# Recurrent cell's gates computed token by token, with split operands and the biases inside the weights

### What is the reference?

```python
x = x + jnp.tanh(g_xattn[0]) * _L0_xattn_ref(_layernorm(x), ctx_768, ...)   # 8 heads, 8 batches
x = x + jnp.tanh(g_ffn[0])   * _L0_ffn_ref(_layernorm(x), ...)              # recurrent over the 8 batches
x = x + jnp.tanh(g_xattn[1]) * _L1_xattn_ref(ctx_768, _layernorm(x), ...)   # own batch
x = x + jnp.tanh(g_ffn[1])   * _L1_ffn_ref(_layernorm(x), ...)              # 32 experts, own batch

def _L0_ffn_ref(x, wf, uf, bf, wi, ui, bi, wc, uc, bc, wo, uo, bo, in_c):
    def step(c, xt):
        ft = sigmoid(xt @ wf.T + c @ uf.T + bf)
        it = sigmoid(xt @ wi.T + c @ ui.T + bi)
        gt = tanh(xt @ wc.T + c @ uc.T + bc)
        return ft * c + it * gt, None
    c_final, _ = lax.scan(step, c0, x)                 # c0 is in_c for every token
    return tanh(x @ wo.T + c_final @ uo.T + bo)
```

### What was edited?

The gates are now computed with tokens on the partitions. Job `xc` transposes the normalised x and the cell into one bank; ScalarE takes a high part of it and VectorE a low part (`xc`). These are stationary, 128x100, and the weights, split the same way into `Wg`, are streamed: 512 columns for f and i together (`gfi`), 256 for `gc`, three products for each of four blocks. The biases become the last row of the x weights: the last channel of the normalised x is set to a constant, and GpSimd subtracts the row that it displaced from all the others. GpSimd and ScalarE make the split weights once, near the start. The cell stays in one buffer, tokens on partitions; the k and q tiles of the first attention have one buffer each instead of two. For the last batch the cell's half (`cl`) and the half of x (`x1`) are transposed separately, and x of the own batch (`xo`) and the final cell are transposed once more for the output product `hx`.

```diff
-            first = [[("v", b, 2)], [("xt", n), ("wo", b - 1)], [("v", n, 0), ("x1", b - 1)], [("k", n, 1)]]
+            first = [[("v", b, 2)], [("xt", n), ("wo", b - 1)], [("v", n, 0)], [("k", n, 1)]]
             if b % 2 == 0:
-                second = [[("k", b, 2), ("q", b, 1)], [("k", b, 3), ("gc", b - 2)], [("k", n, 0), ("gf", b - 1)]]
+                second = [[("k", b, 2), ("q", b, 1)], [("k", b, 3), ("gc", b - 2)], [("xc", b - 1), ("k", n, 0), ("v", n, 1)]]
             else:
-                second = [[("k", b, 2), ("gc", b - 2)], [("k", b, 3), ("k", n, 0)], [("q", n, 0), ("gf", b - 1)]]
+                second = [[("k", b, 2), ("gc", b - 2)], [("k", b, 3), ("k", n, 0), ("v", n, 1)], [("xc", b - 1), ("q", n, 0)]]
...
-            second.append([("v", n, 1), ("gi", b - 1), ("ot", b)])
+            second.append([("gfi", b - 1), ("ot", b)])
...
-        AFTER0 = [("gc", NB - 2), ("kt", 0), ("kt", 1), ("wo", NB - 1), ("kt", 2)] + [(n, NB - 1) for n in ("x1", "gf", "gi", "gc")]
+        AFTER0 = [("gc", NB - 2), ("kt", 0), ("kt", 1), ("wo", NB - 1), ("kt", 2)] + [(n, NB - 1) for n in ("cl", "x1", "gfi", "gc", "xo")]
...
-            sp.dma_start(WF[:, :, :, :], wffn.rearrange("p (g k n) -> p g k n", g=8, k=KD)).then_inc(ld_wf, 16)
+            sp.dma_start(Wg_raw[:, :, :], chunks(wgate, 2 * KD)).then_inc(ld_wf, 16)
+            sp.dma_start(last_rows, rows[3 * D:7 * D].partition_broadcast(128)).then_inc(ld_wf, 16)
+            sp.dma_start(WFO[:, :, :], chunks(wout, 2 * KD)).then_inc(ld_wf, 16)
...
+            def over_last(w, k, lo, done):
+                n = 128 if k == 0 else 127
+                pool.tensor_tensor(w[0:n, k, :], w[0:n, k, :], last_rows[0:n, lo:lo + w.shape[2]], ALU.subtract).then_inc(done, 1)
+            def gates_low(k, n):
+                pool.wait_ge(wg_high, n)
+                pool.tensor_tensor(Wg[1][:, k, :], Wg_raw[:, k, :], Wg[0][:, k, :].bitcast(F), ALU.subtract).then_inc(wg_split, 1)
...
+            pool.wait_ge(ld_wf, 48)
+            for k in range(KD):
+                over_last(Wg_raw[:, :, :], k, 0, wg_raw)
             power0(2)
             pool.wait_ge(ld_wo, 16)
...
-                q = [t[:, b // 2 % 2, c, lo:lo + S] for t in qT0]
-                k = [t[:, b % 2, c, :] for t in kT0]
+                q = [t[:, c, lo:lo + S] for t in qT0]
+                k = [t[:, c, :] for t in kT0]
...
-            def gates(dst, b, g):
-                if b == NB - 1:
-                    return gates_of_x(dst, b, g)
-                for i in range(KD):
-                    part = dst[:, i * S:(i + 1) * S]
-                    for k in range(KD):
-                        pe.matmul(part, WF[:, g, k, i * 128:(i + 1) * 128], xT2[:, b % 2, k, :], start=k == 0, stop=False)
-                    for k in range(KD):
-                        m = pe.matmul(part, WF[:, OVER_CELL + g, k, i * 128:(i + 1) * 128], cell2[:, b % 2, k, :], start=False, stop=k == KD - 1)
+            GATES = {"gfi": (0, 2 * D), "gc": (2 * D, D)}
+            def gates(key, pieces):
+                lo, n = GATES[key[0]]
+                for j in pieces:
+                    m = product(J1.bank(key)[0:S, 0:n], [t[:, j, :] for t in xc], [t[:, j, lo:lo + n] for t in Wg],
+                                j == pieces[0] and (key[1] < NB - 1 or j >= KD), j == pieces[-1] and (key[1] < NB - 1 or j < KD))
                 return m
...
+                elif name == "xc":
+                    pe.wait_ge(xn1, b + 1)
+                    turn_rows(dst, XN1[:, b % 2, :], KD)
+                    pe.wait_ge(celld, b + 1)
+                    m = turn_rows(dst[:, KD * S:2 * KD * S], cell2, KD)
...
+            pe.wait_ge(normed, NB)
             pe.wait_ge(celld, NB + 1)
-            for k in range(KD):
-                m = pe.matmul(hx, cell2[:, NB % 2, k, :], WF[:, UO_, k, :], start=False, stop=k == KD - 1)
+            turn_rows(bank[7], cell2, KD).then_inc(cell_t, 1)
+            pe.wait_ge(cell_e, 1)
+            for k in range(KD, 2 * KD):
+                m = pe.matmul(hx, xo_cT[:, k, :], WFO[:, k, :], start=False, stop=k == 2 * KD - 1)
...
-                elif name == "gf":
-                    for i in range(KD):
-                        m = act.activation(gate_fi[:, i, :], src[:, i * S:(i + 1) * S], ACT.Tanh, bias=half_bias[:, i:i + 1], scale=0.25)
...
+                elif name == "gfi":
+                    act.activation(gate_fi[:, :], src[0:S, :], ACT.Tanh, scale=0.25).then_inc(e1a, 1)
                 elif name == "gc":
-                    for i in range(KD):
-                        m = act.activation(gate_c[:, i, :], src[:, i * S:(i + 1) * S], ACT.Tanh, bias=colv[:, BC + i:BC + i + 1], scale=0.5)
+                    act.activation(gate_c[:, :], src[0:S, 0:D], ACT.Tanh, scale=0.5).then_inc(e1a, 1)
...
+            def gates_high(k):
+                act.wait_ge(ld_wf, 48)
+                act.wait_ge(wg_raw, KD)
+                copy(Wg[0][:, k, :], Wg_raw[:, k, :]).then_inc(wg_high, 1)
...
+                if p == 2:
+                    gates_high(2)
+                if p == 3:
+                    gates_high(3)
+                    gates_high(0)
+                if p == 4:
+                    gates_high(1)
...
+                elif name == "xc":
+                    low(key, xc[1][:, :, :], chunks(src[:, 0:2 * KD * S], 2 * KD), xc[0][:, :, :]).then_inc(e1v, 1)
```

More of the change, by code:

```diff
@@ L32 @@
 HEADS0 = NB * H0
-LNX_G, LNX_B, LNL_G, LNL_B, QN_G, KN_G, IN_C, BF, BI, BC = 0, 2, 4, 6, 8, 9, 10, 12, 14, 16
-NCOLS = 18
-WF_, WI_, WC_, OVER_CELL, WO_, UO_ = 0, 1, 2, 3, 6, 7
+LNX_G, LNX_B, LNL_G, LNL_B, QN_G, KN_G = 0, 2, 4, 6, 8, 9
+NCOLS = 10
+NGATE = 3 * D
 class Jobs:
@@ L77, in before, with build @@
         return self.left[same[-1]] if same else None
-def build(nc, x, consts_in, ctx, ctx_t, mask, rows, w0, wo0, wffn, wlat, wctx, wo1, wrt, wmoe, ident_in, out):
+def build(nc, x, consts_in, ctx, ctx_t, mask, rows, w0, wo0, wgate, wout, wlat, wctx, wo1, wrt, wmoe, ident_in, out):
     F = mybir.dt.float32
@@ L128, in build @@
         oTl = sb("oTl", [128, 2, 4, S], R)
[L130 to L137, removed]
+        WFO = sb("WFO", [128, 2 * KD, D])
+        XNo = sb("XNo", [S, D])
+        xo_cT = sb("xo_cT", [128, 2 * KD, S])
+        cell2 = sb("cell2", [S, D])
         Wlat = sb("Wlat", [128, KD, 3 * I1])
@@ L170, in build @@
         ksq = in_slot1(LT * C + 2 * LP + LT * I1, LT * I1, LT)
+        last_rows = w_raw[1][:, LT * C + 2 * LP:LT * C + 2 * LP + 4 * D]
         W0H = sb("W0H", [128, 3, KD, I0], R, early)
@@ L180, in build @@
         xnT0 = [sb(n, [128, KD, 2 * S], R, early) for n in ("xnT0H", "xnT0L")]
-        qT0 = [sb(n, [128, 2, 4, 2 * S], R, early) for n in ("qT0H", "qT0L")]
+        qT0 = [sb(n, [128, 4, 2 * S], R, early) for n in ("qT0H", "qT0L")]
+        kT0 = [sb(n, [128, 4, LE], R, early) for n in ("kT0H", "kT0L")]
         Wo0 = [sb(n, [128, 4, D], R, early) for n in ("Wo0H", "Wo0L")]
-        kT0 = [sb(n, [128, 2, 4, LE], R, early) for n in ("kT0H", "kT0L")]
         oT0 = sb("oT0", [128, 4 * S], F, early)
@@ L186, in build @@
         PT0 = sb("PT0", [128, H0, LT * S], F, early)
+        with ExitStack() as brief:
+            Wg_raw = sb("Wg_raw", [128, 2 * KD, NGATE], F, brief)
+        Wg = [sb(n, [128, 2 * KD, NGATE], R, early) for n in ("WgL", "WgH")][::-1]
+        xc = [sb(n, [128, 2 * KD, S], R, early) for n in ("xcH", "xcL")]
+        gate_fi = sb("gate_fi", [S, 2 * D], F, early)
+        gate_c = sb("gate_c", [S, D], F, early)
+        kept = sb("kept", [S, D], F, early)
+        entered = sb("entered", [S, D], F, early)
         early.close()
@@ L470, in _ @@
                     power0(b + 3)
+                if b == 0:
+                    for n, k in enumerate((2, 3, 0)):
+                        gates_low(k, n + 1)
+                if b == 1:
+                    gates_low(1, 4)
                 if b:
@@ L474, in _ @@
                 if b == 2:
+                    for k in range(KD):
+                        over_last(WFO[:, :, :], k, NGATE, wo_raw)
                     pool.wait_ge(ld_mask, 16)
@@ L606, in beside @@
                     m = turn_rows(dst, XN1[:, b % 2, :], KD)
+                elif name == "cl":
+                    pe.wait_ge(celld, b + 1)
+                    m = turn_rows(dst, cell2, KD)
+                elif name == "xo":
+                    pe.wait_ge(own_t, NB)
+                    m = turn_rows(dst, XNo, KD)
                 elif name == "k":
@@ L646, in beside @@
                         m = product(dst[0:S, 0:D], [t[:, b % 2, c, :] for t in (oTh, oTl)], [w[:, c, :] for w in Wo0], c == 0, c == 3)
-                elif name == "gf":
+                elif name == "gfi":
                     if b == 0:
[L649 to L654, removed]
+                        pe.wait_ge(wg_split, 2 * KD)
+                    emptied(("xc" if b < NB - 1 else "x1", b))
+                    m = gates(key, range(2 * KD) if b < NB - 1 else range(KD))
                 elif name == "gc":
```

(80 more changed lines are left out.)

60 lines of the change are left out of this document (20 added, 40 removed).

### Where does the old version spend its time?

The page is one execution under the profiler, slowest core; times in us unless marked ns, Lnnn a source line. Parts: engine busy times, 40 slices in busy tenths (PEclk is TensorE's granted clock), DMA queues, the critical chain, the costliest instruction groups (busy, mean ns, idle before and its releaser), DMA issues.

```text
span 285.6 us, 5485 instructions; the slowest of 8 cores (284.3 to 285.6 us)
## 1 busy us (share of the span) xinstructions
PE 271.3 (95%) x2078; PEld 217.6 (76%) x2078; DVE 180.4 (63%) x425; ACT 146.3 (51%) x374; POOL 56.6 (20%) x73
## 2 busy tenths in 40 slices
PE   6899989999999999999999999998999998999995
PEld 2467767989888888888988898777975555777774
DVE  3668778647767864876673773468545645966740
ACT  1746654635644555464664464576443513756530
POOL 1270613100250500131040050037241200000000
PEclk9999999999999999999999999999999979999999
DMA  6999670010010001000000000039150193283200
GB/s 130 305 269 363 149 287 0 2 52 2 0 54 0 5 8 46 0 3 0 2 0 3 0 3 2 0 105 332 26 203 0 43 364 110 89 313 114 73 0 17
DMA packets 5906, 24.84 MB, mean 87 GB/s; under 512 B 1027, under 2 KB 1456, under 8 KB 4600
## 3 DMA queue, kind: packets, MB, share of 16 engines
q1 hardware_dynamic: 5880, 24.49, 26.6%
HBM read 24.38 MB, written 0.10 MB: 86 GB/s over the span
## 4 chain that ended last, share of the span: by engine, by line
PE 74%; DVE 11%; issue 7%; ACT 5%; POOL 1%; POOLq 0%; DVEq 0%; ACTq 0%
PE bank L516 10%; PE bank L518 8%; PE bank L517 8%; PE bank L539 6%; PE bank L590 6%; PE bank L588 6%; PE bank L555 6%; PE bank L866 5%; PE bank L527 5%; ACT P L920 3%; PE bank L677 2%; DVE nmax L1162 2%; PE bank L628 2%; PE bank L627 2%; PE bank L561 1%
## 5 line engine op out<-in xcount | busy, mean ns | idle before, releaser
L920 ACT ACTIVATE P<-bank,nmax 100x361 f32<-100x361 f32 x64 | 35.5, 560 | 45.8 <-DVE nmax L1162 45.8
L389 POOL TENSOR_TENSOR RS<-MV,nhalf 100x1 f32<-100x1 f32 x18 | 11.2, 620 | 163.3 <-DVE MV L1119 157.1
L1162 DVE TENSOR_REDUCE nmax<-bank 100x1 f32<-100x361 f32 x64 | 31.0, 525 | 3.2 <-PE bank L555 3.1
L1168 DVE COPY PT<-bank 128x300 f32<-128x300 f32 x32 | 14.9, 465 | 26.2 <-PE bank L527 25.2
L1126 DVE TENSOR_TENSOR kT0L<-bank,kT0H 128x362 fp32r<-128x362 f32 x32 | 17.0, 532 | 19.5 <-ACT kT0H L900 19.5
L1239 DVE TENSOR_TENSOR wL<-w_raw,wH 128x1024 fp32r<-128x1024 f32 x18 | 21.5, 1220 | 11.0 <-ACT wH L900 8.2
L588 PE MATMUL bank<-xT,WF 128*128 128x100 f32 x168 | 25.2, 273 | 1.1 <-DVE cell L1228 1.1
L590 PE MATMUL bank<-cell,WF 128*128 128x100 f32 x168 | 25.6, 275 | 0.0
L527 PE MATMUL bank<-ident,P 100*128 100x100 f32 x192 | 22.9, 252 | 1.9 <-ACT P L920 1.6
L588 PEld LDWEIGHTS bank<-xT,WF 128*128 128x128 f32 x168 | 23.0, 191 | 1.9 <-issue 1.4
L527 PEld LDWEIGHTS bank<-ident,P 100*128 100x128 f32 x192 | 18.6, 142 | 4.8 <-ACT P L920 4.0
(11 more groups left out here) (232 smaller groups left out, 655.0 us busy)
## 6 DMA issues: line engine op xcount, KB each, us to landing
w_raw<-in_wmoe SPq DMA_DIRECT2D x5, 1536.0 KB, 7.0
w_raw<-in_wmoe SPq DMA_DIRECT2D x4, 1024.0 KB, 8.9
cT<-in_ctx_t SPq DMA_DIRECT2D x8, 362.0 KB, 5.9
WF<-in_wffn SPq DMA_DIRECT2D x1, 2048.0 KB, 16.6
w_raw<-in_wmoe SPq DMA_DIRECT2D x4, 512.0 KB, 3.9
w_raw<-in_w SPq DMA_DIRECT2D x6, 256.0 KB, 7.2
Wlat<-in_wlat SPq DMA_DIRECT2D x1, 768.0 KB, 8.9
X<-in_x SPq DMA_DIRECT2D x1, 600.0 KB
```

The source lines that it names most:

```text
L920: act.activation(P[:, g % 3, 0:L], SBANK[g % AHEAD][0:S, 0:L], ACT.Exp, bias=nmax[:, g:g + 1], accum_out=esum[:, g:g + 1]).then_inc(expd, 1)
L1162: dve.tensor_reduce(nmax[:, g:g + 1], SBANK[g % AHEAD][0:S, 0:L], AX.X, ALU.max, negate=True).then_inc(maxed, 1)
```

### How fast was the old version?

| | us |
|---|---|
| median of 3 runs | 289.69 |
| profiled execution, its own time | 287.41 |
| profiled span, slowest core | 285.6 |
| PE busy (share of span) | 271.3 (95%) |
| DVE busy | 180.4 (63%) |
| ACT busy | 146.3 (51%) |
| POOL busy | 56.6 (20%) |

### What did the forecast say?

The prediction took TensorE to bound the kernel where the change acts; -4.8 us (six steps), +1.1 us (end of first half) and +1.5 us (start) gave -2.2 us, or 287.4 us, range 284.0 to 291.6 us.

### Did it help?

Change in run time: +4.5%.

The changed kernel takes 302.44 us (median, 302.32 to 302.72) where the one before took 289.62 us in the same comparison: a ratio of 1.0451, with a 95% interval of 1.0431 to 1.0472. It is slower by some 13 us.

A forecast was written before the change was run, and what follows sets the result against it.

The forecast's parts named there:

- the six steps from batch 0 to batch 6: Six gate steps in the full stretch, 0.8 us less each on TensorE: 4.8 us saved.
- the seventh step: Cell's new detour (transpose, high part on ScalarE, low part on VectorE, gates) should eat what TensorE saves there.
- About 1.5 us of new stalls near the start: Near the start: GpSimd's row subtraction from two blocks ahead of the statistics, plus four ScalarE copies; 1.5 us of stalls.
- TensorE bounds the kernel where the change acts, and a step becomes 0.8 us cheaper: TensorE busy 59.93 of 60 us from 100 to 160 us; a step falls from 5.7 to 4.9 us.
- About 1.1 us more at the end of the first half: Before the output product: final cell transposed (0.35 us) and copied (0.34 us), last x's low part; 1.1 us more.
- The rival that the prediction named: Start-up work blocks VectorE, late maxima and exponentials; TensorE waits about 1 us in seven steps: 293 us, no separate chance.

### Why was the prediction wrong?

The kernel became 13 us slower, not 2.2 us faster, and the main cause is not the new gates' work on TensorE but the work around them. About half of the loss is the once-only preparation of the gate weights near the start: GpSimd does it ahead of the small powers of the statistics, and beside VectorE's standardisations. With the same work moved behind them, the kernel took 296.4 us instead of 302.4 us (ratio to the kernel before 1.021 instead of 1.045). Most of the rest is the last batch, where the gates must wait for the cell to be transposed and split and TensorE's clock falls over that wait: the stretch on core 0 from the statistics of batch 6 to those of batch 7 grew from 16.7 to 21.3 us.

Term by term, on core 0: the start was put at +1.5 us and measured +7.4 us; the six steps from batch 0 to batch 6 were put at -4.8 us and measured -1.0 us; the seventh step was put at 0 and measured +4.7 us; the end of the first half was put at +1.1 us and measured +1.9 us. That makes -2.2 us and +13.0 us.

- **"About 1.5 us of new stalls near the start."** The step that missed by most: the statistics of batch 0 came 7.4 us later on core 0, and 11 us later if the slowest cores of the two profiles are compared. The subtraction of the displaced row was priced well (1.9 us a block), but as if it were spread over idle time. It stood, with a wait for loads until 32 us on the slowest core, in front of small powers that VectorE waits for, and ScalarE's copies waited for it in turn. And GpSimd's four further subtractions, which make the low parts of the gate weights at 1.8 us each, were not in the sum at all: with only these left out, the kernel took 297.7 us, by the ratios 3.8 us less than one with them on the same chip.
- **VectorE was held by GpSimd.** One standardisation of 100x256 took 5.48 us beside 5.4 us of those low-part subtractions, and another 2.5 us; with only these subtractions left out both took 0.4 us again. The Trainium skill, "SBUF — State Buffer", section "Who interferes with whom", states that a VectorE `tensor_scalar` in its two-port mode and GpSimd contend for a shared pair of ports, and that the one that issues second is blocked for the whole instruction of the other. The trace agrees that the second one is blocked: VectorE started 0.06 us behind GpSimd (42.57 and 42.51 us), though in which mode it ran no run shows. Here it was held not for one instruction but until GpSimd's three in a row were over.
- **"In the step of batch 6 the cell's detour eats the saving."** The right place, much undersized. Before, the first gate product began 0.15 us after the new cell was ready. After, 3.8 us passed: the transposes, then in ScalarE's queue two exponentials and a 1.05 us copy of expert weights ahead of the high part, then the low part on VectorE. With that one copy placed behind the high part, the stretch shrank from 21.3 to 20.4 us. And the wait brought a second loss that was not thought of at all: the granted clock fell, and the products of 512 columns took 0.43 us each instead of 0.23 us. With filler products in the gaps they ran at full clock and the stretch took 19.1 us.
- **"TensorE bounds the kernel where the change acts, and a step becomes 0.8 us cheaper."** Right in the work. Over the five full steps from batch 1 to batch 6, TensorE's busy time on core 0 fell from 119.06 to 115.05 us, which is 0.80 us a step. But its idle time rose from 0.8 to 3.5 us in them, so the time fell by 1.3 us where 4.0 us were counted. Here the step that failed is that what TensorE saves is saved in time. As soon as it was relieved it waited for the new cell (1.6 us in three waits, none before) and for VectorE's copies of the transposed exponentials (1.6 us, 0.5 us before). No wait for the k and q tiles, which have one buffer now instead of two, shows among them.
- **"About 1.1 us more at the end of the first half."** The right mechanism, undersized: 1.9 us (9.93 to 11.84 us on core 0). No run changed this part.
- **The rival that the prediction named** was a blocking of VectorE at the start together with late maxima and exponentials, at 1 us of waits in each of seven steps, or 293 us. VectorE was blocked at the start, but at one place and for far more than 1 us; in the full steps the new waits came to about 0.5 us each. No rival put 7 us on the start or a fallen clock on the last batch, so the range of 284.0 to 291.6 us was far too low.

How much of the loss in the last batch could be won back with both the queue's order and the clock mended in one kernel was not tried. What the wait costs beyond the one copy, and what each of GpSimd's and ScalarE's parts of the preparation costs by its place, was not separated.

### What carries over to other kernels?

Work done once is not cheap because it is small: see in whose fixed order it stands, what it waits for, and what runs beside it. Keep long GpSimd instructions away from VectorE's tensor-scalar work in SBUF (here one took 5.48 us instead of 0.41 us), and let them wait for it where they must stand close. When an engine that is busy 99% of the time is relieved, look in each round for what it would wait for next, and count the gain only up to there. And before an operand is sent through a transpose and a split on its way into a recurrence, look at the queues it joins where the schedule is tightest.

### What did the runs show of the hardware?

- A 100x256 `tensor_scalar` of VectorE in SBUF took 5.48 us beside three back-to-back `tensor_tensor` of GpSimd (5.40 us), and 0.41 us without them. An addition of VectorE with both operands in SBUF (100x256) took 0.93 us at 93.4 us of the changed kernel, beside a 100x256 `tensor_tensor` of GpSimd (0.74 us), and 0.43 us at 90.0 us, where GpSimd had only a 100x1 instruction running.
- On the slowest core of the changed kernel TensorE was busy 2.1 of 5.3 us ahead of 208.3 us, nearly all of it with transposes, and the granted clock of the next 5.2 us was 0.53, which is 1.2 GHz for nearly all of it; with three filler products in those waits the clock was 1.00 over the whole stretch from batch 6 to batch 7.
- The load of the output weights, 512 KB, took 19.9 us from issue to landing and ended at 32.4 us on the slowest core, behind the others of the start. With a semaphore of its own for it, GpSimd was released at 25.9 to 30.4 us on the eight cores, by the 512 KB broadcast of the displaced rows, instead of at 29.8 to 32.5 us.
